# Weights' loads held behind the first gathers, w0 in one load, and no warm-up matmuls in a recommender tower

### What is the reference?

```
e = stack([tbl_f[ids[:, f]] for f in range(39)], axis=1)      # 512 x 39 x 16
def cin_layer(X0, Xi, W, b):                                   # H = 128
    Wr = W.reshape(H, 39, Fi)
    return einsum('hjk,bjd,bkd->bhd', Wr, X0, Xi) + b[None, :, None]
Xi = X0 = e
for W, b in ((W0, b0), (W1, b1), (W2, b2)):                    # Fi = 39, 128, 128
    Xi = cin_layer(X0, Xi, W, b)
    res.append(Xi.sum(axis=2))
z = concatenate(res, axis=1)
h = concatenate([z, dense_ctx], axis=1)
h = maximum(h @ W_top1 + b_top1, 0)
h = maximum(h @ W_top2 + b_top2, 0)
y = h @ W_top3
```

### Which lines change?

The second to fifth part of w1 are now all issued by SyncE: the second waits for the first unit's second gather, the third for its third gather, the fourth for the second part, the fifth for the third part. The two arrays of w0, 117 rows each, become one array of 128 rows and one load. VectorE sums w0 ahead of the masks and splits the first part of w1 ahead of the low half of x0. All warm-up matmuls and the tile of ones they read go.

```
             sp.dma_start(picks1_sb[:, :], picks1).then_inc(picks1_loaded, 16)
+            sp.wait_ge(one_gathered[0][1], 16)
+            load_w1(1)
+            sp.wait_ge(one_gathered[0][2], 16)
+            load_w1(2)
+            sp.wait_ge(w1_loaded[1], 16)
+            load_w1(3)
             sp.dma_start(b1_rows[:, :], b1_row.to_broadcast([128, H])).then_inc(b1_loaded, 16)
-            load_w1(2)
-            load_w1(3)
+            sp.wait_ge(w1_loaded[2], 16)
             load_w1(4)
             write_one(1)
...
-            nc.vector.memset(x1_hi[:, 512:COLS].bitcast(F32), 1.0).then_inc(ones_ready, 1)
...
+            dve.wait_ge(w0_loaded, 16)
+            nc.vector.tensor_tensor(w0_sb[:, :, :], w0_both[0:PK, 0:QT, :], w0_both[0:PK, QT:2 * QT, :], ALU.add
+                                    ).then_inc(w0_ready, 1)
             for g in range(GATHERS0):
                 mask_first(g)
+            split_w1(0)
             dve.wait_ge(x0_high, 1)
...
-            dve.wait_ge(w0_loaded, 32)
-            nc.vector.tensor_tensor(w0_sb[:, :, :], w0_sb[:, :, :], w0b_sb, ALU.add).then_inc(w0_ready, 1)
             multiply_first(0, 0, TILES_A)
             multiply_first(1, TILES_A, QT)
-            split_w1(0)
             low_x1(0)
...
-            pe.wait_ge(ones_ready, 1)
-            warm(WARM_UP)
             pe.wait_ge(consts_loaded, 16)
-            spread_first(0)
-            warm(WARM_STEP)
-            spread_first(1)
-            warm(WARM_STEP)
-            spread_first(2)
+            for g in range(GATHERS0):
+                spread_first(g)
             shift_first()
-            warm(WARM_LAST)
             pe.wait_ge(w0_ready, 1)
...
-            nc.scalar.dma_start(w0_sb[:, :, :], w0a).then_inc(w0_loaded, 16)
-            nc.scalar.dma_start(w0b_sb, w0b).then_inc(w0_loaded, 16)
-            for part in range(2):
-                j0, j1 = W1_PARTS[part], W1_PARTS[part + 1]
-                nc.scalar.dma_start(w1_sb[:, j0:j1, :], w1[:, j0:j1, :]).then_inc(w1_loaded[part], 16)
+            nc.scalar.dma_start(w0_both, w0).then_inc(w0_loaded, 16)
+            j1 = W1_PARTS[1]
+            nc.scalar.dma_start(w1_sb[:, 0:j1, :], w1[:, 0:j1, :]).then_inc(w1_loaded[0], 16)
```

More of the change, by code:

```diff
@@ L83 @@
 W2_PARTS = (0, 8, 16, 24, 32, FIELDS)
-WARM_UP, WARM_STEP, WARM_LAST = 24, 4, 3
 G_SPLIT = FIELDS // 2
@@ L149, with build @@
 assert FPG0 * GATHERS0 == FIELDS and all(len(fields_of(g)) == GF for groups in A_GROUPS for g in groups)
-def build(nc, picks0, picks1, tables, x_one, x_pairs, w0a, w0b, w1, w2, consts_in, b1_row, ctx_in, wt1, wt1c, wt2,
+def build(nc, picks0, picks1, tables, x_one, x_pairs, w0, w1, w2, consts_in, b1_row, ctx_in, wt1, wt1c, wt2,
           out):
@@ L205, in build @@
         x2t = sb("x2t", [128, 2, H])
-        w0b_sb = parts[0:PK, 1, 0:QT, :]
-        masked = parts[0:ROWS_G0, 1, QT:QT + GATHERS0, :]
+        w0_both = parts[:, 1, 0:2 * QT, :]
+        masked = parts[0:ROWS_G0, 1, 2 * QT:2 * QT + GATHERS0, :]
         x0_split = sb("x0_split", [TK, 128], F32R)
@@ L248, in build @@
         mlp_loaded = sem("mlp_loaded")
-        ones_ready, ring_ready, bias_ready, w0_ready = sem("ones_ready"), sem("ring_ready"), sem("bias_ready"), sem("w0_ready")
+        ring_ready, bias_ready, w0_ready = sem("ring_ready"), sem("bias_ready"), sem("w0_ready")
         x0_masked, x0_spread, x0_high = sem("x0_masked"), sem("x0_spread"), sem("x0_high")
@@ L584, in _ @@
         def _(pe):
-            def warm(times):
-                for _ in range(times):
-                    nc.tensor.matmul(a_ps[2][:, :], x1_hi[:, 512:640], x1_hi[:, 512:COLS], start=True, stop=True)
             def spread_first(g):
@@ L891 @@
         w[SPT - 1::SPT, QT - 1] = 0
+    w0_rows = np.zeros((128, 2 * QT, H), np.float32)
+    w0_rows[:PK] = np.concatenate([w0a, w0b], axis=1)
     by_j = lambda w: w.reshape(H, FIELDS, H).transpose(2, 1, 0)
@@ L907 @@
     shared = {
-        "tables": tables, "w0a": w0a, "w0b": w0b,
+        "tables": tables, "w0": w0_rows,
         "w1": by_j(a["L0_rec_W1"]), "w2": by_j(a["L0_rec_W2"]), "consts_in": consts,
```

### Where does the old version spend its time?

How to read it: one execution, slowest core, us unless ns; L and a number is a source line. 1 busy time by engine, 2 the same in 40 slices (tenths; PEclk the granted TensorE clock), 3 DMA queues, 4 the chain that set the end, 5 groups by cost and what they waited for, 6 DMA issues and landing times.

```text
span 129.6 us, 1674 instructions; the slowest of 8 cores (120.5 to 129.6 us)
## 1 busy us (share of the span) xinstructions
PE 110.8 (85%) x491; PEld 87.9 (68%) x491; DVE 75.0 (58%) x180; ACT 73.4 (57%) x245; POOL 77.5 (60%) x71
## 2 busy tenths in 40 slices
PE   5990294878978988999849899999799999999993
PEld 4770283586756767777648688868587866869982
DVE  1010203146698499875938785958778999761000
ACT  0311001036982885299495989997869998710042
POOL 0487778020189969989746497799993887400000
PEclk9999655555699999999999999999999999999999
DMA  1989833417730205951184000000065000000000
GB/s 49 255 199 307 309 37 83 95 37 248 199 135 5 22 8 158 269 202 15 42 266 142 3 0 0 0 3 0 0 209 215 0 0 0 0 0 0 5 0 0
DMA packets 8038, 11.39 MB, mean 88 GB/s; under 512 B 4781, under 2 KB 5775, under 8 KB 8029
## 3 DMA queue, kind: packets, MB, share of 16 engines
q1 hardware_dynamic: 6809, 9.50, 24.3%
q10 hardware_dynamic: 548, 1.63, 4.2%
q0 software_dynamic: 672, 0.16, 1.6%
HBM read 11.06 MB, written 0.23 MB: 87 GB/s over the span
## 4 chain that ended last, share of the span: by engine, by line
PE 60%; DVE 23%; issue 9%; ACT 3%; another core or an unknown queue 2%; DVEq 0%; ACTq 0%
PE a_ps L653 13%; PE d_ps L653 11%; PE quad_ps L634 11%; PE a_ps L588 9%; DVE parts L517 6%; DVE x2t L526 5%; DVE products_all L466 5%; PE quad_ps L733 4%; DVE w_lo L436 4%; PE g_bank L684 2%; PE d_ps L593 2%; ACT parts L789 2%; PE a_ps L674 2%; DVE w_split L480 1%
## 5 line engine op out<-in xcount | busy, mean ns | idle before, releaser
L789 ACT ACTIVATE parts<-a_ps,xt 128x128 f32<-128x128 f32 x160 | 44.7, 401 | 5.8 <-PE a_ps L653 5.7
L302 POOL TENSOR_TENSOR parts<-parts 128x512 f32<-128x512 f32 x23 | 29.6, 1288 | 19.9 <-ACT parts L789 19.0
L517 DVE SCALAR_TENSOR_TENSOR parts<-d_ps,xt,parts 128x128 f32<-128x128 f32 x88 | 25.4, 342 | 6.2 <-PE d_ps L653 5.6
L653 PE MATMUL a_ps<-w_hi,x_hi 128*128 128x512 f32 x48 | 22.6, 471 | 0.7 <-ACT x_hi L768 0.5
L634 PE MATMUL quad_ps<-products_all,w_sb 117*128 117x256 f32 (+1 forms) x70 | 17.6, 376 | 6.0 <-DVE products_all L466 4.8
L653 PE MATMUL a_ps<-w_lo,x_hi 128*128 128x512 f32 x48 | 19.6, 409 | 1.1 <-DVE w_lo L436 1.1
L653 PE MATMUL a_ps<-w_hi,x_lo 128*128 128x512 f32 x48 | 19.5, 406 | 0.0
L285 POOL DMA_INDIRECT emb<-tables_dram,rows x15 | 17.3, 1152 | 3.4 <-issue 2.9
L634 PEld LDWEIGHTS quad_ps<-products_all,w_sb 117*128 117x128 f32 x70 | 12.2, 218 | 10.2 <-issue 6.7
L588 PE MATMUL a_ps<-x_hi 128*128 128x512 f32 x35 | 14.2, 573 | 1.5 <-DVE x_hi L528 1.5
L653 PE MATMUL d_ps<-w_hi,x_hi 128*128 128x512 f32 (+1 forms) x32 | 14.8, 464 | 0.1
(11 more groups left out here) (93 smaller groups left out, 146.4 us busy)
## 6 DMA issues: line engine op xcount, KB each, us to landing
w_sb<-w_dram SPq DMA_DIRECT2D x5, 512.0 KB, 5.6
shifted<-x_pairs SPq DMA_DIRECT2D x3, 819.0 KB
w_sb<-w_dram SPq DMA_DIRECT2D x2, 448.0 KB, 6.5
w_sb<-w_dram SPq DMA_DIRECT2D x1, 768.0 KB
shifted<-wt_dram SPq DMA_DIRECT2D x1, 768.0 KB, 4.1
w_sb<-w_dram ACTq DMA_DIRECT2D x1, 512.0 KB
shifted<-wt_dram SPq DMA_DIRECT2D x1, 512.0 KB, 5.4
w_sb<-w0a_dram ACTq DMA_DIRECT2D x1, 409.5 KB
```

What stands on the lines that cost most here:

```text
L302: nc.gpsimd.tensor_tensor(to, parts[:, q % 2, now, :], parts[:, q % 2, more, :], ALU.add).then_inc(pool_added, 1)
L517: nc.vector.scalar_tensor_tensor(now, d_ps[n % D_RING][:, H * at:H * (at + 1)], xt[:, q, j:j + 1], before, ALU.mult, ALU.add).then_inc(vec ...
L653: return nc.tensor.matmul(bank[:, 0:H * len(fields)], x[:, 128 * q:128 * (q + 1)], w[:, fields[0]:fields[-1] + 1, :].rearrange("p j h -> p ...
L789: last = nc.scalar.activation(to, a_ps[n % A_RING][:, H * at:H * (at + 1)], ACT.Copy, scale=xt[:, q, j:j + 1])
```

### What were the times without the change?

| what | value |
|---|---|
| median of 3 runs (lowest to highest) | 132.44 us (131.24 to 133.36) |
| the profiled execution | 131.37 us, span 129.6 us on the slowest core (core 3) |
| spans of all cores | 120.5 to 129.6 us |
| busy share: TensorE, VectorE, ScalarE, GpSimd | 85%, 58%, 57%, 60% |
| warm-up matmuls (a_ps<-x_hi) | 35, 14.2 us busy |
| granted TensorE clock, core 3, in 15-20, 20-25, 25-30, 30-35, 35-40 us | 0.50, 0.50, 0.50, 0.54, 1.00 |
| the same, core 5 | 0.90, 1.00, 1.00, 1.00, 1.00 |
| DMA share and rate, core 3, in 5-10, 10-15, 15-20 us | 0.84, 0.96, 0.40; 220, 319, 89 GB/s |
| transfers of the gathered rows' tile (core 3), issue to landing, least, median, most | 1.6, 1.8, 4.9 us |

### What was expected?

The prediction took the kernel as one chain behind layer 1's start on the slowest core: start at 19 us plus 99 gives a span of 118; with 1.5 for core spread and 1.8 for span to time, about 121.5 us, range 118.5 to 126.

### What happened to the run time?

The edit saved 5.0% of the run time.

The changed kernel takes 124.72 us (median of 4 runs, 124.48 to 128.54) against 131.84 us (median of 4, 130.94 to 133.36) for the kernel before beside it: ratio 0.9497, 95% interval 0.9450 to 0.9544. The profiled execution took 124.48 us with a span of 122.7 us.

A forecast was written before the change was run, and what follows sets the result against it.

The forecast's parts named there:

- The end moves with the start of layer 1: Whole kernel: one long chain behind layer 1's start, the change acting only ahead of it, so the end moves with it.
- The third gather lands at about 10.6 us: First unit's gathers: with most weights held back, the third lands at 8.8 + 1.8, about 10.6 us.
- Layer 1 starts at 19 us: From the third mask: mask and spread 1.2, splits 0.7, shifts 2.0, products 0.7, layer 0 3.3, copy 0.6, reaching 19 us.
- 99 us follow the start: From layer 1's start to the end: 99.2 and 98.6 us followed on two cores before, so 99 was added.
- The predicted span of 118: Profiled span: layer 1's start at 19 us plus the 99 us that follow it.
- the 1.5 us added for the spread between cores: Term added to the span of 118 for the spread between cores, beside 1.8 for the gap between span and time.
- Half clock ahead of and in the first block costs nothing: Shifts, layer 0 and first layer-1 groups run at half clock, yet 99 us still follow, as VectorE's weight splits set the pace.
- Held loads land by about 20 us: The 2.2 MB of loads behind the gathers should land by about 20 us, in time for their groups.
- The strongest way to no gain: Clock stays at half beyond the first block; dense matmuls up to 45 us cost 10 more: about 131.5; no separate chance.

The follow-up runs named there:

- the second profile of the changed kernel: The changed kernel run once more, unaltered, beside the run with the second unit's rows first: median 126.13 us, lowest 123.56.

### Why was the prediction right in the time, and which step of it failed?

**The main cause is that the weights' loads no longer run ahead of the first unit's gathers.** The first masks, which wait for these gathers, moved from 12.7–14.8 us to 9.4–10.1 us, and layer 1 from 22.2–30.4 us to 18.1–21.2 us. With everything of the change kept but the loads issued at once again, the first masks went back to 13.2–16.0 us and the ratio to the kernel before from 0.950 to 0.976 (0.969 to 0.984). With the warm-up matmuls alone taken out of the kernel before, they stayed at 13.3–15.3 us and the ratio was 0.971 (0.959 to 0.983). Loads held and warm-ups kept, the first masks came at 8.8–10.0 us and the lowest time was 124.86 us against 129.53 for the kernel before beside it. So holding brings 2.7% on top of the rest of the change, and 3.6% by the lowest times on top of the kernel before; removing warm-ups brings about 2.9% while the loads are not held and 0.3 to 1.0% by the lowest times once they are (their medians, 128.6 us with warm-ups and 124.72 and 126.13 without, lie further apart).

The mechanism, as rows show it on the slowest cores: before, the third gather was issued at 7.83 us on core 3 and its mask, the last of three that ran from 14.81 us, began at 15.4; in the changed kernel it was issued at 8.21 on core 1 and the mask began at 11.45. DMA share in 10 to 15 us was 0.96 before on that core, 0.69 now on this one. The Trainium skill, page "DMA: Bandwidth & Descriptors", section "Queues, rings and completion order", says that each DMA engine takes turns between the queues that have work for it and that a completion lands only after that engine's earlier writes; the fall from 7.6 to 3.2 us agrees with it.

Point by point:

- *The end moves with the start of layer 1.* Right in direction, not one for one. On the slowest core the start moved by 11.2 us (30.44 to 19.23) and the end of the span by 6.9 (129.6 to 122.7).
- *The third gather lands at about 10.6 us.* Close: the last mask began at 9.8 to 13.4 us, at 11.45 on the slowest core.
- *Layer 1 starts at 19 us.* Right: 18.1 to 19.5 us on seven cores, 19.23 on the slowest, 21.2 on one, core 3, whose third gather was masked only at 13.40 us. But the sum credited the gathers and the warm-ups with all of the slow cores' delay. About 5 us of it on core 1 and 2.5 us on core 3 was TensorE finishing late: matmuls recorded by 20.6 us on core 1 were answered at 25.63, after a release that the trace cannot place. These two cores were 129.5 us long while the six others averaged 121.6. The six gained only 2.2 us (to 119.4), the two slow ones 7.9. Much of the gain of the profiled execution is thus that no core had this lateness, and no step of the prediction named it; that it stayed away there is in part luck. With warm-ups out and loads not held, three cores still had it and started layer 1 at 25.5 to 26.0 us. In 4 of the 10 executions of the changed kernel one or two cores were 3.3 to 6.5 us longer than any other, and these executions took 127.3 to 129.4 us, outside the range; that their cause is the same is not shown, as none of them was traced.
- *99 us follow the start.* **This is the step that failed.** 103.4 us followed on the slowest core and 99.4 to 102.0 on the others, against 96.3 to 100.2 before. The predicted span of 118 became 122.7; the 1.5 us added for the spread between cores took a part of that, and the width of the range did the rest: 124.48 and 124.72 us lay inside 118.5 to 126, but 3 us above the 121.5 forecast.
- *Half clock ahead of and in the first block costs nothing, as VectorE's splits of the weights set the pace there; one core ran 99.2 us from a start at half clock and another 98.6 from one at full clock.* The reason was wrong, but the sum did not suffer, as its 99 us came from a core at half clock. The core at full clock was a poor yardstick: it started at 22.18 us, ahead of its weights, and needed 9.9 us to the second unit's layer 0 because it waited for them. Core 0 before, at full clock with its weights there, needed 8.66 us; after, at half clock, 10.45. On the slowest core after, TensorE was busy for all of 20 to 25 us and VectorE for 3.97 us of it. The full clock came back by about 25 us there.
- *Held loads land by about 20 us.* Roughly: the fifth part landed at 19.0 to 24.0 us.
- *The strongest way to no gain, the clock staying at half into the dense matmuls, 10 us.* Did not happen at that size: the slowest core's matmuls of 512 columns follow one another every 0.23 us in the dense stretch after 25 us. But the half clock came back for a while near 60 us and cost that core 1.7 us.

What stands in place of "99 us follow", on the slowest core: first, rows that come just when they are needed. The third unit's rows landed at about 30 to 34 us before and were used at 37.9 to 46.6, 6 to 13 us later. Now they land at 32.6 to 38.5 and are used 0 to 3 us later. On the slowest core VectorE waited 1.69 us for them, its products then took 3.00 us instead of 2.17, and TensorE stood 3.46 us instead of 0.85: 2.6 of the 4.3 us given back on that core. Second, a granted clock of 0.50 near 60 us, after TensorE had stood 2.11 us for products: from the third unit's layer 0 on this core took 82.3 us, against 80.6 on core 3, which stood as long there and kept the full clock. That is the other 1.7 us, and it need not come from the change: one core had such a stretch before, three had one after, and three with the loads issued at once. On cores that had the full clock in the first block before, its loss there comes on top (1.8 us on core 0).

With the loads issued at once and the rest of the change kept, 99.0 to 100.7 us followed the start. So the 99 us hold without warm-ups, and the growth comes with the held loads and the earlier start, which no run parts from each other.

Two other orders of the transfers did not win the rows' share back. With the waits of the last two weight parts taken out, the third unit's rows still landed at 34.3 to 38.2 us and the ratio was 0.943 (0.932 to 0.953), not told apart from 0.950. With the second unit's rows ahead of those parts, ScalarE waited 1.80 and 2.99 us for the weights instead, and the lowest time was 124.80 us against 123.56 for the unaltered change beside it. What the DMA engines do between 30 and 40 us (share 0.73 and 0.83 on the slowest core) is the likely limit; no run took bytes away, so this is argued and not shown.

Still open: what makes TensorE finish late on some cores, and so how much of what holding brings is the earlier gathers themselves and how much is fewer late cores.

### What carries over to other kernels?

Small gathers that a chain waits for should be in flight before bulk weights are queued; here that brought the first masks forward by 3 to 5 us, with the weights still nearly in time. When a start is moved, list every later arrival with its slack: a tail measured at the old start holds only as far as the transfers that used to come 6 to 13 us early are early still. And take the slowest core's excess apart before crediting it to a cause: two of eight cores were 8 us longer than the other six on average, in part for a reason that the change did not address by design.

### What did the runs show of the hardware that was not expected?

**The granted clock recorded early in the program is not the pace.** The windows of core 1 after (window: length, busy time and count of TensorE, then of its weight loads, VectorE, ScalarE and GpSimd, the granted clock, DMA share, GB/s) and its timeline:

```profile
20.00:25.00 5.00, 5.00 (x13) 3.83 (x13) 3.97 (x8) 4.57 (x13) 4.33 (x4) 1.00 0.46 119
```

```profile
24.49 0.61 PE L654 MATMUL d_ps<-w_hi,x_hi 128*128 128x512 f32 x1
24.91 0.41 PE L654 MATMUL d_ps<-w_lo,x_hi 128*128 128x512 f32 x1
25.16 0.40 PE L654 MATMUL d_ps<-w_hi,x_lo 128*128 128x512 f32 x1
```

The record says 1.00, but up to 24.9 us a matmul of 512 columns follows the last after 0.42 to 0.43 us, the pace that core 3 before had from 30.44 us at a granted clock of 0.50 (1.2 GHz), and only then after about 0.23 us, that of 2.4 GHz. Early in a program the spacing of like matmuls is the better witness.

**VectorE's two-input operations beside GpSimd take up to 2.6 times as long.** Timeline of core 4 after:

```profile
25.51 0.74 POOL L309 TENSOR_TENSOR diag<-xt,consts 128x312 f32<-128x312 f32 x1
25.63 2.79 DVE L442 TENSOR_TENSOR w_lo<-w_sb,w_hi 128x896 fp32r<-128x896 f32 x1
26.18 1.28 POOL L302 TENSOR_TENSOR parts<-parts 128x512 f32<-128x512 f32 x1
...
28.48 0.50 PE L654 MATMUL a_ps<-w_lo,x_hi 128*128 128x512 f32 x1 [2.07 <-DVE w_lo L442]
```

The split takes 1.08 us where no GpSimd operation on tensors runs beside it (core 1 before, at 38.53 us, with only a gather on GpSimd). Here it overlaps 0.62 and 1.28 us of such operations and is 1.71 us longer, and TensorE waits 2.07 us for it. The Trainium skill, page "SBUF — State Buffer", section "Who interferes with whom", says that a VectorE operation with two inputs in SBUF and a GpSimd operation that reads SBUF contend, and that the order of issue decides which of the two blocks. That they contend agrees with 1.71 us of delay beside 1.90 us of overlap; the order is not so clear here, as the second GpSimd operation began after the split.

**TensorE's results can be late by 5 us and more without a wait in the record.** Matmuls recorded by 20.6 us were answered at 25.63 and 25.71 (core 1 before), and layer 0 recorded from 13.98 for 3.33 us was answered at 23.22 on core 5 in the second profile of the changed kernel.
